# A two-layer graph network on one core: entries listed in three column bands, W1 multiplied in the stream, layer 2's gathers behind the stream

## The chip, the core and the metric

The kernel runs on one core of a Trainium2 chip. The metric is the device time of one execution in microseconds (us); lower is better. The core has five engines, each with its own order of instructions: TensorE (PE, matmuls), VectorE (DVE), ScalarE (ACT), GpSimd (POOL) and SyncE (SP, which only issues transfers here). They meet through semaphores, which the program sets out by hand: a wait in an engine's order holds everything behind it on that engine.

## The reference

There are 10000 nodes with 128 features. `adj` is a 10000 x 10000 float32 matrix with a full diagonal; off the diagonal an entry is non-zero with probability 0.0002, so a row has about two such entries.

```
h   = item @ W_item.T + b_item
x1  = layernorm(x  + relu(adj @ h + x @ W_user.T + b_user))
d   = sum(adj, axis=1) ** -0.5
out = layernorm(x1 + relu((d[:, None] * adj * d[None, :]) @ x1 @ W1))
```

## The kernel before

**Layer 0, the stream.** The matrix is read once, as 79 tiles of 128 rows, each in four pieces of 2500 columns (1.25 MB). SP issues the loads into two full row buffers, which are eight pieces. For each piece ACT takes the sign (L688) into one of four sign buffers, and PE "folds" it (L522): five matmuls of 128 x 500 with powers of two pack the twenty column blocks of a row into one number for each of 500 positions. From the folded tile DVE reads the places of the non-zeros of each row and lists them. Off-diagonal entries of a tile stand in a list, 128 to a chunk. POOL fetches their values from `adj` (L444) and the item rows (L448) by indirect transfers, called gathers here, three of each per tile. DVE builds a scatter matrix M (128 x 128, the entry's value at its row) for each chunk (L897, in layer 2 L1032), and PE sums M x rows (L557) and M x ones (L560, the row sums). ACT copies x's transpose (L715, from L551) and the aggregate (L717, L718), and PE projects both with the weights (L569 to L571). The rest is a residual and a layernorm on DVE. The scaled x1 is stored to `y_scratch` by ACT's queue (L734). The steps of one tile are spread over seven iterations (LAG), so that at any time each engine works at different steps of different tiles.

**Between the layers.** A counter of faults (rows with more entries than slots, or lists that ran over) is read by every engine; if it isn't zero, a dense branch computes everything again from the matrix. It isn't taken with these inputs.

**Layer 2.** Each tile needs rows of `y_scratch` for its listed entries. POOL adds a turn (L469) and gathers two chunks per tile (L475); a third chunk, for what spills over the 256, is shared by four tiles (L471). So there are 158 + 20 = 178 gathers. SP loads the tile's own rows, PE sums over M (L596), multiplies with W1 (L604), and DVE and ACT do residual and layernorm. All of it comes after the stream.

The order of everything is written out by hand, in one loop per engine.

Of the kernel before, what the change touches and what calls it, by code (L numbers as in the profile page):

```python
# [15 lines left out]
GROUP = 4  # L16
# [4 lines left out]
RING = 4  # L21
LAG = 7
LAG2 = 7
# [4 lines left out]
def gnn_kernel(nc, x, adj, item, W_item, b_item, W_user, b_user, W1, out):  # L28

# [20 lines left out]
    NE = CH * P  # L50
    OWN = (CH - 1) * P
    GROUPS = -(-NT // GROUP)
    XT = 8
    XG = -(-NT // XT)
    RING2 = 2 * GROUP
    NF = 2 + SLOTS
    assert CW * NB == N and NB % PIECES == 0 and NB <= 24 and CW <= 512
# [5 lines left out]
    with ExitStack() as ctx:  # L63
# [13 lines left out]
        sgn = [sb(f"sgn{b}", [P, PIECES]) for b in range(2)]  # L77
        pow2 = sb("pow2", [P, NB, P], BF16)
        ident = sb("ident", [P, P])
        before = sb("before", [P, P])  # L80
        shift = sb("shift", [P, P])
        delta = sb("delta", [P, P])
        iota_i = sb("iota_i", [P, NE], I32)
        iota_e = sb("iota_e", [P, NE])
        entry_no = sb("entry_no", [P, CH])
        halves = sb("halves", [P, SLOTS])
# [9 lines left out]
        junk16 = sb("junk16", [P, SLOTS])  # L96
        rowcodes = [sb(f"rowcodes{b}", [P, 1 + SLOTS]) for b in range(2)]
        lowest = sb("lowest", [P, 1])
        sgnsum = sb("sgnsum", [P, 1])
        bad = sb("bad", [P, 1])  # L100
        most = sb("most", [P, 1])
        steps_m = sb("steps_m", [P, NE])
# [3 lines left out]
        code = sb("code", [P, CH])  # L106
        col = sb("col", [P, CH])
        jix = [sb(f"jix{b}", [P, CH], U32) for b in range(RING)]
# [4 lines left out]
        jall = sb("jall", [P, GROUPS * GROUP * CH])  # L113
        jshared = sb("jshared", [P, GROUPS])
        jixs = [sb(f"jixs{b}", [P, 1], U32) for b in range(2)]
        Gs = [sb(f"Gs{b}", [P, P]) for b in range(2)]
        ones_m = sb("ones_m", [P, P])
        spill = [sb(f"spill{b}", [P, 1]) for b in range(GROUP + 1)]
        over = sb("over", [P, 1])
        entry_pos = sb("entry_pos", [P, CH])  # L120
# [93 lines left out]
        s2_var = sem("variance2_ready")  # L214
        s2_std = sem("std2_ready")
        s2_n = sem("norm2_steps")
        s2_o = [sem(f"out_ready{b}") for b in range(2)]
        s2_ost = [sem(f"out_stored{b}") for b in range(2)]


# [939 lines left out]
```

## Time and profile before

| | us |
|---|---|
| median of 3 runs | 1409.75 (1409.29 to 1410.82) |
| the profiled execution, its time | 1409.86 |
| the profiled execution, its span | 1408.3 |
| busy in the span: PE, DVE | 1058.5 (75%), 1084.3 (77%) |
| busy in the span: ACT, POOL | 864.2 (61%), 688.8 (49%) |

The profile is of one execution. Its span runs from the first to the last recorded instruction, and the execution's own time is a little longer than the span. Busy shares are averages over two stages: the stream takes some 1115 us, what is left some 293.

### The profile page before, as it was taken

Reading aid. Unit: us, or ns where it says so; the run is one execution under the profiler, and the core shown is the slowest. Engines: PE = TensorE matmul, PEld = TensorE weight load, DVE = VectorE, ACT = ScalarE, POOL = GpSimd, SP = SyncE. Lnnn points to the kernel's source line nnn. Section 1 sums busy time; section 2 is a strip of 40 time slices with the busy share of each in tenths; the row PEclk is TensorE's granted clock in tenths of the full one; section 3 lists DMA queues with packets and bytes.
Section 4 is the critical chain, followed back from the end, with each engine's and each line's share of the span. In section 5 each row is a group of like instructions: output and inputs, shape, how many; then the busy total and the mean of one; then the engine's idle time right before and its main releaser. Section 6 shows DMA issues by size and latency. Waiting matters only on the chain.

```text
span 1408.3 us, 21855 instructions
## 1 busy us (share of the span) xinstructions
PE 1058.5 (75%) x5297; PEld 692.5 (49%) x5297; DVE 1084.3 (77%) x5980; ACT 864.2 (61%) x1268; POOL 688.8 (49%) x918
## 2 busy tenths in 40 slices
PE   3788888877788878877878778878777857656565
PEld 1345455445454545544545545545444546555554
DVE  3578788878888878878878878887887666777775
ACT  6677677777767767768767767777775412222221
POOL 1344444444434444535443544444444348888884
PEclk9577778888878878879888889787987676787876
DMA  9999999999999999999999999999998013333332
GB/s 377 389 410 409 353 408 411 350 412 408 375 397 410 357 396 409 397 378 410 408 344 410 409 359 410 409 381 410 407 410 284 19 29 85 96 95 94 93 97 60
DMA packets 131897, 449.47 MB, mean 319 GB/s; under 512 B 35866, under 2 KB 86296, under 8 KB 91765
## 3 DMA queue, kind: packets, MB, share of 16 engines
q1 hardware_dynamic: 77108, 410.50, 73.0%
q0 software_dynamic: 20864, 22.14, 6.4%
q10 hardware_dynamic: 33792, 15.38, 3.8%
q8 instruction: 45, 0.74, 0.2%
q14 instruction: 88, 0.71, 0.1%
HBM read 442.92 MB, written 10.24 MB: 322 GB/s over the span
## 4 chain that ended last, share of the span: by engine, by line
DMA 45%; SPq 13%; POOL 12%; PE 12%; issue 11%; ACT 4%; DVE 2%; ACTq 0%; POOLq 0%; DVEq 0%
DMA adj_rows<-in_adj_dram 43%; POOL G L475 9%; SPq L341 8%; SPq L316 4%; ACT signs L688 4%; PE bank L522 3%; PE bank L557 3%; PE bank L560 3%; DMA feat<-in_x_dram 2%; PE bank L546 1%; POOL Gs L471 1%; POOL vix L469 1%; PE bank L596 1%; DMA G<-y_scratch,jix 1%; PE bank L551 0%
## 5 line engine op out<-in xcount | busy, mean ns | idle before, releaser
L688 ACT ACTIVATE signs<-adj_rows 128x2500 bf16<-128x2500 f32 (+1 forms) x316 | 720.9, 2281 | 144.1 <-DMA adj_rows<-in_adj_dram 141.1
L522 PE MATMUL bank<-signs,pow 128*128 128x500 bf16 (+1 forms) x1580 | 466.0, 434 | 217.6 <-ACT signs L688 215.7
L522 PEld LDWEIGHTS bank<-signs,pow 128*128 128x128 bf16 (+1 forms) x1580 | 144.3, 107 | 454.3 <-ACT signs L688 211.9
L448 POOL DMA_INDIRECT G<-in_L_gnn_item_feat_dram,jix x237 | 238.2, 1005 | 72.2 <-issue 72.2
L444 POOL DMA_INDIRECT vraw<-in_adj_dram,vix x237 | 225.8, 953 | 74.2 <-issue 74.1
L438 POOL TENSOR_TENSOR vix<-rel,tile_base 128x3 uint32<-128x3 uint32 x79 | 14.7, 186 | 492.6 <-DVE rel L946 460.1
L596 PE MATMUL bank<-M,G 128*128 128x128 f32 x474 | 116.1, 370 | 92.8 <-DMA G<-y_scratch,jix 53.2
L475 POOL DMA_INDIRECT G<-y_scratch,jix x158 | 152.9, 968 | 40.0 <-issue 31.0
L596 PEld LDWEIGHTS bank<-M,G 128*128 128x128 f32 x474 | 93.2, 265 | 107.6 <-issue 57.9
L557 PE MATMUL bank<-M,G 128*128 128x128 f32 x632 | 118.6, 351 | 0.0
L717 ACT COPY aggT<-bank 128x128 f32<-128x128 f32 x79 | 20.9, 265 | 154.7 <-PE bank L560 154.7
L557 PEld LDWEIGHTS bank<-M,G 128*128 128x128 f32 x632 | 114.4, 269 | 0.0
L560 PE MATMUL bank<-M,ones_col 128*1 128x128 f32 x632 | 110.1, 333 | 0.0
L546 PEld LDWEIGHTS bank<-fields,steps_m 128*128 128x128 f32 x474 | 92.8, 264 | 24.8 <-issue 10.6
L765 ACT ACTIVATE sq<-mv 128x1 f32<-128x1 f32 x79 | 16.0, 203 | 134.0 <-DVE mv L1066 131.1
L546 PE MATMUL bank<-fields,steps_m 128*128 128x18 f32 x474 | 81.6, 305 | 5.6 <-DVE steps_m L909 5.6
L1032 DVE TENSOR_SCALAR M<-iota_e,rall,vall 128x128 f32<-128x128 f32 x237 | 82.3, 350 | 2.1 <-PE bank L596 2.1
L954 DVE SCALAR_TENSOR_TENSOR res<-bank,feat 128x128 f32<-128x128 f32 x79 | 22.7, 287 | 73.3 <-PE bank L571 73.3
L560 PEld LDWEIGHTS bank<-M,ones_col 128*1 128x1 f32 x632 | 55.8, 98 | 39.7 <-issue 9.2
L1040 DVE TENSOR_SCALAR zs<-bank,dinv 128x128 f32<-128x128 f32 x79 | 27.5, 349 | 59.8 <-PE bank L604 59.3
L838 DVE TENSOR_REDUCE lowest<-bank 128x1 f32<-128x500 f32 x79 | 53.6, 678 | 18.8 <-PE bank L522 15.6
L897 DVE TENSOR_SCALAR M<-iota_e,rall,vall 128x128 f32<-128x128 f32 x237 | 67.4, 341 | 0.0
(145 smaller groups left out, 1922.5 us busy)
## 6 DMA issues: line engine op xcount, KB each, us to landing
adj_rows<-in_adj_dram SPq DMA_DIRECT2D x312, 1250.0 KB, 24.0
G<-in_L_gnn_item_feat_dram ACTq DMA_DIRECT2D x78, 64.0 KB, 7.8
y_scratch<-y ACTq DMA_DIRECT2D x78, 64.0 KB
G<-y_scratch SPq DMA_DIRECT2D x78, 64.0 KB
out_dram<-y ACTq DMA_DIRECT2D x78, 64.0 KB
feat<-in_x_dram SPq DMA_DIRECT2D x9, 512.0 KB, 25.7
vraw<-in_adj_dram,vix POOLq DMA_INDIRECT x237, 5.9
G<-in_L_gnn_item_feat_dram,jix POOLq DMA_INDIRECT x237, 6.0
```

What stands on the lines that cost most here:

```text
L341: sp.dma_start(xall[:, t0:t1, :], x[t0 * P:t1 * P, :].rearrange("(b p) d -> p b d", p=P)).then_inc(s_x[g % 2], 16)
L444: pool.indirect_dma_start(vraw[pp][:, q:q + 1], None, adj_flat, bass.IndirectOffsetOnAxis(ap=vix[pp][:, q:q + 1], axis=0)).then_inc(s_vg[p ...
L448: pool.indirect_dma_start(G[pp][:, q, :], None, item, bass.IndirectOffsetOnAxis(ap=jix[pp][:, q:q + 1], axis=0), bounds_check=N - 1, oob_i ...
L475: pool.indirect_dma_start(G[pp][:, q, :], None, y_dram, bass.IndirectOffsetOnAxis(ap=jix[pp][:, q:q + 1], axis=0)).then_inc(s2_G[pp], 16)
L522: last = nc.tensor.matmul(psM[pp][:, 0:CW], pow2[0:n, blk, :], signs[p][0:n, j * CW:(j + 1) * CW], start=(blk == 0), stop=(blk == NB - 1))
L546: last = nc.tensor.matmul(psF4[:, q, :], steps_m[:, q * P:(q + 1) * P], fields[p2_2][:, :], start=True, stop=True)
L557: nc.tensor.matmul(psA[:, 0:P], G[pp][:, q, :], M[p2][:, q, :], start=(q == 0), stop=(q == CH))
L560: last = nc.tensor.matmul(psA[0:1, P:2 * P], ones_col[:, :], M[p2][:, q, :], start=(q == 0), stop=(q == CH))
L596: last = nc.tensor.matmul(psA2[p2][:, 0:P], rows[q], M[p2][:, q, :], start=(q == 0), stop=(q == CH))
L688: nc.scalar.activation(signs[p][0:n, :], adj_rows[b][0:n, p * PW:(p + 1) * PW], ACT.Sign, accum_out=sgn[b][0:n, p:p + 1]).then_inc(s_sign[ ...
L897: last = nc.vector.tensor_scalar(M[p2][:, q, :], iota_e[:, 0:P], rall[:, bass.ds(t * CH + q, 1)], vall[:, bass.ds(t * CH + q, 1)], ALU.is_ ...
L1032: ins = nc.vector.tensor_scalar(M[p2][:, q, :], iota_e[:, 0:P], rall[:, bass.ds(t * CH + q, 1)], vall[:, bass.ds(t * CH + q, 1)], ALU.is_e ...
```

## The change

- Entries of a tile are listed in three bands of columns, one chunk of 128 for each band (a third of the tiles' columns each; q = 0 is the highest band). Per tile and band there is one list, kept in SBUF for both layers (`jall`, `rall`, `vall`).
- x1 is transposed (L629), multiplied with W1 (L634) and scaled (L1037) while the stream runs. The result stays in SBUF (`zacc`), and is stored to `y_dram` by ACT (L783).
- The matrix is loaded into a ring of 7 pieces, and signs go into a ring of 3.
- Layer 2 has 3 x 79 = 237 gathers with a bounds check (L482). `early` gives those that are issued between the tiles: none while the stream runs (EARLY = 0), up to four (LATE = 4) in each iteration behind it, from bands 2 and 1. That makes 32; the other 205 wait until the last tile's y is stored. Own rows come from `zacc` by a matmul with the identity.
- Layer 2 starts without a wait for the counter of faults, which is read at the end.
- PE's and ACT's orders in an iteration are written anew.

```diff
-GROUP = 4
-RING = 4
-LAG = 7
-LAG2 = 7
+RING = 3
+ADJ_RING = 7
+SIGN_RING = 3
+EARLY = 0
+LATE = 4
+GRING = 8
+MRING = 4
...
-        adj_rows = [sb(f"adj_rows{b}", [P, N]) for b in range(2)]
-        feat = sb("feat", [P, NT, C])
-        xall = feat[:, :, 0:D]
-        signs = [sb(f"signs{p}", [P, PW], BF16) for p in range(PIECES)]
+        arena = sb("arena", [P, A_END])
+        piece = [arena[:, s * PW:(s + 1) * PW] for s in range(ADJ_RING)]
...
+        signs = [sb(f"signs{s}", [P, PW], BF16) for s in range(SIGN_RING)]
...
+    early = []
+    listed_chunks = set()
+    for i in range(ITERS - 1):
+        room = EARLY if i < NT else LATE
+        now = []
+        for q in (2, 1):
+            for t in range(NT):
+                if len(now) < room and (t, q) not in listed_chunks and t <= i - 8 and LAST_TILE[q] <= i - 8:
+                    now.append((t, q))
+                    listed_chunks.add((t, q))
+        early.append(now)
...
-                for p in range(PIECES):
-                    sp.wait_ge(s_sign[p], 2 * k + b - 1 if not isinstance(k, int) or k else 0)
-                    sp.dma_start(adj_rows[b][0:n, p * PW:(p + 1) * PW],
-                                 adj[bass.ds(r0, n), p * PW:(p + 1) * PW]).then_inc(s_adj[b][p], 16)
+            def load(t):
+                n = height(t)
+                for p in range(PIECES):
+                    k = PIECES * t + p
+                    if k >= ADJ_RING:
+                        j = k - ADJ_RING
+                        sp.wait_ge(s_sign[j % PIECES], j // PIECES + 1)
+                    sp.dma_start(piece[k % ADJ_RING][0:n, :],
+                                 adj[rows(t), p * PW:(p + 1) * PW]).then_inc(s_adj[k % ADJ_RING], 16)
...
-                        pool.wait_ge(s2_agg, t - (RING - 1) if not isinstance(t, int) else max(t - (RING - 1), 0))
-                        pool.wait_ge(s2_jix, t + 1)
-                        pool.wait_ge(s2_turn, t)
-                        pool.tensor_tensor(vix[pp][:, :], ring_step[:, :], ring_step[:, :], ALU.add).then_inc(s2_turn, 1)
-                        if pp == 0:
-                            pool.indirect_dma_start(Gs[g2][:, :], None, y_dram,
-                                                    bass.IndirectOffsetOnAxis(ap=jixs[g2][:, 0:1], axis=0)
-                                                    ).then_inc(s2_Gs[g2], 16)
-                        for q in range(CH - 1):
-                            pool.indirect_dma_start(G[pp][:, q, :], None, y_dram,
-                                                    bass.IndirectOffsetOnAxis(ap=jix[pp][:, q:q + 1], axis=0)
-                                                    ).then_inc(s2_G[pp], 16)
+            def gather_y(c):
+                t, q = order[c]
+                known = min((LAST_TILE[q] + 1) * P, N)
+                pool.wait_ge(s_L2, max(c - (GRING - 1), 0))
+                pool.indirect_dma_start(G2[c % GRING][:, :], None, y_dram[0:known, :],
+                                        bass.IndirectOffsetOnAxis(ap=jall[:, t * CH + q:t * CH + q + 1], axis=0),
+                                        bounds_check=known - 1, oob_is_err=False).then_inc(s_G2[c % GRING], 16)
...
+            for i in range(ITERS):
+                for t, q in early[i]:
...
+                    gather_y(chunk_of[t, q])
...
+            wait_stored(NT - 1)
+            for c in range(NEARLY, NT * CH):
+                gather_y(c)
...
-                        rows = [G[pp][:, q, :] for q in range(CH - 1)] + [Gs[g2][:, :], G[pp][:, CH, :]]
-                        for q in range(CH + 1):
-                            last = nc.tensor.matmul(psA2[p2][:, 0:P], rows[q], M[p2][:, q, :],
-                                                    start=(q == 0), stop=(q == CH))
-                        last.then_inc(s2_agg, 1)
...
-                        nc.tensor.matmul(psZ2[p2][:, 0:D], aggT2[p2][:, :], W1sb[:, :],
-                                         start=True, stop=True).then_inc(s2_z, 1)
+            for t in range(NT):
+                pe.wait_ge(s_acc, NEARLY)
...
+                pe.wait_ge(s_u, max(t - (len(psL2) - 1), 0))
+                nc.tensor.matmul(psL2[t % len(psL2)], ident[:, :], zacc[:, t, :], start=True, stop=False)
+                for c in (chunk_of[c] for c in rest_of[t]):
+                    pe.wait_ge(s_M2, c + 1)
+                    pe.wait_ge(s_G2[c % GRING], 16 * (c // GRING + 1))
+                    nc.tensor.matmul(psL2[t % len(psL2)], M2[c % MRING][:, :], G2[c % GRING][:, :],
+                                     start=False, stop=(c == last_chunk[t])).then_inc(s_L2, 1)
...
+            def scale_y(t):
+                dve.wait_ge(s_W1, t + 1)
+                nc.vector.tensor_scalar(zacc[:, t, :], psW, scales[:, t, 0:1], None, ALU.mult).then_inc(s_y, 1)
...
+            def scatter2(c):
+                t, q = order[c]
+                at = t * CH + q
+                dve.wait_ge(s_L2, max(c - (MRING - 1), 0))
+                nc.vector.tensor_scalar(M2[c % MRING][:, :], iota_e[:, :], rall[:, at:at + 1], vall[:, at:at + 1],
+                                        ALU.is_equal, ALU.mult).then_inc(s_M2, 1)
...
-            act.wait_ge(s_flag, 1)
-            faults = act.value_load(flag[0:1, 0:1], min_val=0, max_val=1 << 20)
-            with act.If(faults == 0):
+            act.wait_ge(s_flag, 1)
+            faults = act.value_load(flag[0:1, 0:1], min_val=0, max_val=1 << 20)
+            with act.If(faults == 0):
+                act.wait_ge(s_flag, 1)
```

**ScalarE.** One iteration in the stream, from the sign of piece 0 of a tile to that of the next tile. `signs_foldedN` is TensorE's fold of piece N, which frees the sign buffer (of the same piece a tile back before, of three pieces back after); `adj_landed` is the piece's load, and `aggregate_transposed`, `x_transposed` and `x1_transposed` are transposes on TensorE. Before:

```order
L688 ACTIVATE signs,sgn<-adj_rows 128x2500 [waits signs_folded0,row_codes_ready,adj_landed10]
L688 ACTIVATE signs,sgn<-adj_rows 128x2500 [waits signs_folded1,adj_landed11]
L709 COPY xs<-feat 128x128 [waits x_transposed,weightsT_copied]
L688 ACTIVATE signs,sgn<-adj_rows 128x2500 [waits signs_folded2,adj_landed12]
L715 COPY xT<-bank 128x128 [waits z_ready,x_transposed]
L717 COPY aggT<-bank 128x128 [waits aggregate_ready]
L718 COPY rs<-bank 1x128
L688 ACTIVATE signs,sgn<-adj_rows 128x2500 [waits signs_folded3,adj_landed13]
L725 ACTIVATE sq<-mv 128x2 [waits variance_ready,norm_steps]
L730 DMA G<-in_L_gnn_item_feat_dram 128x128 [waits aggregate_ready]
L734 DMA y_scratch<-y 128x128 [waits y_ready0]
L688 ACTIVATE signs,sgn<-adj_rows 128x2500 [waits signs_folded0,row_codes_ready,adj_landed00]
```

After:

```order
L774 ACTIVATE signs,sgn_all<-arena 128x2500 [waits signs_folded1,adj_landed1]
L807 ACTIVATE sq<-agg 128x2 [waits x1_ready,variance_ready]
L783 DMA y_scratch<-arena 128x128 [waits y_stored2,y_ready]
L793 COPY aggT<-bank 128x128 [waits z_ready,aggregate_transposed]
L794 COPY rs<-bank 1x128
L774 ACTIVATE signs,sgn_all<-arena 128x2500 [waits signs_folded2,adj_landed2]
L820 COPY xT<-bank 128x128 [waits z_ready,x1_transposed,x_transposed]
L824 COPY x1T<-bank 128x128 [waits x1_multiplied]
L774 ACTIVATE signs,sgn_all<-arena 128x2500 [waits signs_folded3,adj_landed3]
L788 DMA own<-in_L_gnn_item_feat_dram 128x128 [waits aggregate_with_diagonal]
L774 ACTIVATE signs,sgn_all<-arena 128x2500 [waits signs_folded0,adj_landed4]
L774 ACTIVATE signs,sgn_all<-arena 128x2500 [waits signs_folded1,adj_landed5]
```

Before, the two copies that wait for TensorE stand together, behind the sign of piece 2. After, one pair stands between the signs of pieces 0 and 1 (L793, L794), the other between those of pieces 1 and 2 (L820, L824).

**TensorE.** The same stretch of an iteration; L522 and L568 are the folds, `signs_written0` to `3` are ScalarE's signs of pieces 0 to 3. Before:

```order
L522 MATMUL bank<-signs,pow 128x500 [waits signs_written0,masks_read0]
L522 MATMUL bank<-signs,pow 128x500 x4
L522 MATMUL bank<-signs,pow 128x500 [waits signs_written1]
L522 MATMUL bank<-signs,pow 128x500 x4
L546 MATMUL bank<-fields,steps_m 128x18 [waits row_steps_ready]
L546 MATMUL bank<-fields,steps_m 128x18 x2
L551 MATMUL bank<-ident,xs 128x128 [waits x_tile_copied]
L557 MATMUL bank<-M,G 128x128 [waits rows_gathered1,own_rows_landed1,scatter_ready]
L557 MATMUL bank<-M,G 128x128 x3
L560 MATMUL bank<-M,ones_col 1x128 x4
L522 MATMUL bank<-signs,pow 128x500 [waits signs_written2]
L522 MATMUL bank<-signs,pow 128x500 x4
```

After:

```order
L568 MATMUL bank<-signs,pow 128x500 [waits masks_read,signs_written0]
L568 MATMUL bank<-signs,pow 128x500 x4
L613 MATMUL bank<-ident,agg 128x128 [waits xT_copied,x1T_copied,aggregateT_copied,aggregate_with_diagonal]
L614 MATMUL bank<-ident,agg 1x128
L568 MATMUL bank<-signs,pow 128x500 [waits signs_written1]
L568 MATMUL bank<-signs,pow 128x500 x4
L587 MATMUL bank<-fields,steps_m 128x20 [waits row_steps_ready]
L587 MATMUL bank<-fields,steps_m 128x20 x2
L606 MATMUL bank<-ident,arena 128x128 [waits x1T_copied,aggregateT_copied,xT_copied]
L629 MATMUL bank<-ident,arena 128x128 [waits aggregateT_copied,xT_copied,x1T_copied,x1_ready]
L596 MATMUL bank<-G,M 128x129 [waits aggregate_with_diagonal,rows_gathered0,scatter_ready]
L596 MATMUL bank<-G,M 128x129 x2
```

The transposes of the aggregate (L613, L614) now stand behind the fold of piece 0, and those of x and x1 (L606, L629) behind the fold of piece 1 and the field products. The sums over the gathered rows (L596, before L557 and L560) are three instead of eight.

**GpSimd.** The end of the program. Before, a stretch in the middle of layer 2, `jix` and `jixs` being lists of row numbers:

```order
L469 TENSOR_TENSOR vix<-ring_step 128x3
L471 DMA Gs<-y_scratch,jixs 128x128
L475 DMA G<-y_scratch,jix 128x128 x2
L469 TENSOR_TENSOR vix<-ring_step 128x3
L475 DMA G<-y_scratch,jix 128x128 x2
L469 TENSOR_TENSOR vix<-ring_step 128x3
L475 DMA G<-y_scratch,jix 128x128 x2
L469 TENSOR_TENSOR vix<-ring_step 128x3
```

After, the last two iterations behind the stream and what follows them:

```order
L511 DMA vraw<-in_adj_dram,vix 128x1 x3
L515 DMA G<-in_L_gnn_item_feat_dram,jall 128x128 x3
L482 DMA Gy<-y_scratch,jall 128x128 x4
L505 TENSOR_TENSOR vix<-rel,tile_base 128x3
L508 TENSOR_TENSOR tile_base<-tile_base,ring_step 128x3
L511 DMA vraw<-in_adj_dram,vix 128x1 x3
L515 DMA G<-in_L_gnn_item_feat_dram,jall 128x128 x3
L482 DMA Gy<-y_scratch,jall 128x128 x229
```

Before, an addition stands ahead of every two or three gathers. After, four gathers stand ahead of a tile's value and item gathers, and the rest follow with nothing between them (the 229 are 24 of the 32, from the last six iterations, and the 205).

## Rows read from the trace of the kernel before

**Rows 1.** Busy time by stretch: from, to, length, engines' busy time, granted clock, DMA share, GB/s.

```profile
core 0: us, PE busy (x) PEld busy (x) DVE busy (x) ACT busy (x) POOL busy (x), PEclk, DMA share, GB/s
100.00:1000.00 900.00, 726.80 (x3675) 446.51 (x3673) 744.26 (x4071) 658.90 (x839) 403.07 (x517) 0.82 0.99 393
1157.60:1390.20 232.60, 143.84 (x762) 129.65 (x763) 162.24 (x927) 52.50 (x228) 188.11 (x255) 0.73 0.38 93
```

**Rows 2.** The chain that ended last, shares by engine.

```profile
DMA 45%; SPq 13%; POOL 12%; PE 12%; issue 11%; ACT 4%; DVE 2%; ACTq 0%; POOLq 0%; DVEq 0%
```

**Rows 3.** Waits of ScalarE, 100 to 1060 us: total, times, longest.

```profile
ACT aggT L717 <- PE bank L560: 131.6, 67, 3.2
...
ACT signs L688 <- DMA adj_rows<-in_adj_dram: 113.3, 123, 2.8
```

**Rows 4.** Timeline of ScalarE: start, duration, line, operation, idle time before it.

```profile
34.30 2.29 ACT L688 ACTIVATE signs<-adj_rows 128x2500 bf16<-128x2500 f32 x1 [3.09 <-DMA adj_rows<-in_adj_dram]
...
699.32 2.28 ACT L688 ACTIVATE signs<-adj_rows 128x2500 bf16<-128x2500 f32 x1
...
701.69 2.27 ACT L688 ACTIVATE signs<-adj_rows 128x2500 bf16<-128x2500 f32 x1
...
704.27 2.29 ACT L688 ACTIVATE signs<-adj_rows 128x2500 bf16<-128x2500 f32 x1 [0.21 <-DMA adj_rows<-in_adj_dram]
...
729.96 0.27 ACT L717 COPY aggT<-bank 128x128 f32<-128x128 f32 x1 [1.95 <-PE bank L560]
...
730.27 2.28 ACT L688 ACTIVATE signs<-adj_rows 128x2500 bf16<-128x2500 f32 x1
...
1077.29 2.29 ACT L688 ACTIVATE signs<-adj_rows 128x2500 bf16<-128x2500 f32 x1 [0.44 <-DMA adj_rows<-in_adj_dram]
...
1112.73 2.28 ACT L688 ACTIVATE signs<-adj_rows 16x2500 bf16<-16x2500 f32 x1
```

**Rows 5.** Timeline of TensorE behind one fold, full granted clock.

```profile
706.70 1.23 PE L522 MATMUL bank<-signs,pow 128*128 128x500 bf16 x5 [1.28 <-ACT signs L688]
707.77 0.74 PE L546 MATMUL bank<-fields,steps_m 128*128 128x18 f32 x6
708.36 0.31 PE L551 MATMUL bank<-ident,xs 128*128 128x128 f32 x1
708.50 1.06 PE L557 MATMUL bank<-M,G 128*128 128x128 f32 x8
709.49 1.03 PE L560 MATMUL bank<-M,ones_col 128*1 128x128 f32 x8
```

**Rows 6.** Timeline of TensorE in a stretch of lower granted clock.

```profile
719.79 2.24 PE L522 MATMUL bank<-signs,pow 128*128 128x500 bf16 x5 [2.87 <-ACT signs L688]
...
723.05 2.27 PE L522 MATMUL bank<-signs,pow 128*128 128x500 bf16 x5 [1.01 <-ACT signs L688]
725.11 1.31 PE L546 MATMUL bank<-fields,steps_m 128*128 128x18 f32 x6
726.25 0.45 PE L551 MATMUL bank<-ident,xs 128*128 128x128 f32 x1
726.50 1.91 PE L557 MATMUL bank<-M,G 128*128 128x128 f32 x8
```

**Rows 7.** Timeline of GpSimd: item gathers (L448), then gathers of layer 2.

```profile
1067.32 1.02 POOL L448 DMA_INDIRECT G<-in_L_gnn_item_feat_dram,jix  x1 [0.30 <-issue]
...
1069.95 1.00 POOL L448 DMA_INDIRECT G<-in_L_gnn_item_feat_dram,jix  x1 [0.30 <-issue]
...
1158.35 0.96 POOL L471 DMA_INDIRECT Gs<-y_scratch,jixs  x1 [0.49 <-issue]
1159.62 0.95 POOL L475 DMA_INDIRECT G<-y_scratch,jix  x1 [0.30 <-issue]
...
1391.73 0.94 POOL L475 DMA_INDIRECT G<-y_scratch,jix  x1 [0.30 <-issue]
```

**Rows 8.** The gathers of L475 in layer 2: ns min/median/max, first, last.

```profile
L475 POOL DMA_INDIRECT G<-y_scratch,jix x158: 940/947/1271, 1159.6 to 1391.7; - x158
```

**Rows 9.** Costliest groups of the page: a scatter matrix on VectorE.

```profile
L1032 DVE TENSOR_SCALAR M<-iota_e,rall,vall 128x128 f32<-128x128 f32 x237 | 82.3, 350 | 2.1 <-PE bank L596 2.1
```

More of the change, by code:

```diff
@@ L214, in gnn_kernel @@
[L214 to L218, printed above, removed]
         GB = 4
@@ new lines, in _, with wait_stored @@
+            seen = -1
+            def wait_stored(t):
+                for b in range(RING):
+                    last = t - (t - b) % RING
+                    if last >= 0:
+                        pool.wait_ge(s_yst[b], stored(last))
+            for i in range(ITERS):
+                for t, q in early[i]:
+                    if LAST_TILE[q] > seen:
+                        seen = LAST_TILE[q]
+                        wait_stored(seen)
+                    gather_y(chunk_of[t, q])
+                t = i - 2
@@ L575, in _ @@
-            iterations(pe, body, LAG)
-            pe.wait_ge(s_fin, 1)
-            nc.tensor.matmul(psS[0:1, 0:1], bad[:, :], ones_col[:, :], start=True, stop=True).then_inc(s_flagp, 1)
+                pe.wait_ge(s_sign[p], t + 1)
+                if p == 0:
+                    pe.wait_ge(s_mread, max(t - 1, 0))
+                src = signs[(PIECES * t + p) % SIGN_RING]
+                for j in range(BPP):
+                    blk = p * BPP + j
+                    last = nc.tensor.matmul(psM[t % 2][:, 0:CW], pow2[0:n, blk, :], src[0:n, j * CW:(j + 1) * CW],
+                                            start=(blk == 0), stop=(blk == NB - 1))
@@ new lines, in entry_fields, with aggregate @@
+            def entry_fields(t):
+                pe.wait_ge(s_steps, t + 1)
+                for q in range(CH):
+                    last = nc.tensor.matmul(psF4[:, q, :], steps_m[:, q, :], fields[t % 2][:, :], start=True, stop=True)
+                last.then_inc(s_fld, 1)
+            def aggregate(t):
+                r = t % RING
+                pe.wait_ge(s_M, t + 1)
+                pe.wait_ge(s_G[r], 16 * CH * (t // RING + 1))
+                pe.wait_ge(s_aggv, t)
+                for q in range(CH):
+                    last = nc.tensor.matmul(psG, M[t % 2][:, q, :], G[r][:, q, :],
+                                            start=(q == 0), stop=(q == CH - 1))
+                last.then_inc(s_agg, 1)
@@ L741, in _ @@
+            for b in range(nnorm, len(batches)):
+                normalize(b)
             act.wait_ge(s_flag, 1)
@@ L997, in _ @@
+            for b in range(nnorm, len(batches)):
+                norm2(b)
             dve.wait_ge(s_flag, 1)
```

1078 lines of the change are left out of this document (574 added, 504 removed).

## The prediction

> **What bounds the kernel now.** I read the busy times by stretch first. From 100 to 1000 us the 16 DMA engines are busy 0.99 of the time and move 393 GB/s, while no engine is busy for more than 83% [rows 1]: this is the stage in which the adjacency streams past, and the stream sets its pace. The chain that ended last agrees, with DMA as its largest part at 45% [rows 2]. The waits say how much slack stood behind the stream. ScalarE (ACT) waited for adjacency pieces 123 times, 113.3 us in all, but also 131.6 us for TensorE, 67 times, ahead of the copy of the aggregate [rows 3]. So ACT had one wait for TensorE in each tile, 131.6/67 = 1.96 us of it, and still had time over. The pace comes from ACT's own records: tile 2 begins at 34.30 and tile 77 at 1077.29, so a tile takes (1077.29 - 34.30)/75 = 13.9 us, and the last sign ends at 1112.73 + 2.28 = 1115.0 [rows 4].
>
> The second stage is layer 2. From 1157.6 on GpSimd (POOL) is busy 188.11 of 232.60 us (81%), and DMA only 0.38 [rows 1]. The records show what POOL does: one gather after another, 1.27 us from the start of one to the next (1158.35 to 1159.62) [rows 7], of which 0.947 us is the median gather itself [rows 8]. The last begins at 1391.73 and takes 0.94, and the span ends at 1408.3, 15.6 us on. The profiled execution took 1409.86, 1.56 us more than its span; the median of the runs is 1409.75, so a sum made against this execution needs no shift.
>
> **Stage one: the bytes stay, ACT's loop changes.** The four pieces per tile are loaded as before, so DMA still asks for 13.9 us per tile. What moves is the place of ACT's waits. Before, signs 0, 1 and 2 of a tile follow each other, and the one wait, ahead of sign 3, is for sums behind the fold of piece 1: sign 2 is made meanwhile. After, ACT waits twice, each time for a step behind the fold of the sign it has just made: the copy of the transposed aggregate waits for a transpose behind the fold of piece 0, and the copy of the transposed x and x1 waits for transposes behind the fold of piece 1. ACT makes a sign, hands it to TensorE, waits for fold and transpose, copies, and only then makes the next. Neither half can overlap the other.
>
> At full clock, from the rows: start of a sign to the start of the next, 2.37 us (699.32 to 701.69); start of a sign to the start of its fold, 2.43 (704.27 to 706.70); fold to the next product, 1.07; three small field products, 0.59 (707.77 to 708.36); a transpose, 0.14 (708.36 to 708.50), or 0.31 where its end is waited for; two of the eight row-sum products stand in for the small one beside the transposed aggregate, 1.03 x 2/8 = 0.25; from the first of two copies to the next sign, 0.31 (729.96 to 730.27) [rows 4, 5]. The loop is then:
> - signs 3 and 0 up to sign 1: 2.37 + 2.43 + 1.07 + 0.14 + 0.25 + 0.31 = 6.57;
> - sign 1 up to sign 2: 2.43 + 1.07 + 0.59 + 0.14 + 0.31 + 0.31 = 4.85;
> - sign 2 to sign 3: 2.37.
>
> That is 13.8 us, just at DMA's 13.9. At the half clock the same steps are longer: fold to next 2.06 (723.05 to 725.11), field products 1.14, transposes 0.25 and 0.45 [rows 6]. Now the backlog counts too: behind sign 3 TensorE has its fold, the W1 product (0.46, as one transpose) and five small offset products (5/3 of 1.14 = 1.90) before the fold of sign 0. So 2.43 + 2.06 + 0.46 + 1.90 + 2.06 + 0.25 + 0.46 + 0.31 = 9.93, then 2.43 + 2.06 + 1.14 + 0.25 + 0.45 + 0.31 = 6.64, and 2.37: 18.9 us. The granted clock of the stream is 0.82 [rows 1], which between levels 0.5 and 1 means 0.36 of the time at the half. Tiles per microsecond average, so a tile takes 1/(0.64/13.8 + 0.36/18.9) = 15.3 us. The bounds are the two ends that DMA and the half clock give, 13.9 and 18.9; I stay at 15.3 because the kernel before, whose TensorE did similar folds and also waited for signs, was granted 0.82. VectorE (DVE) was busy 744.26/900 x 13.9 = 11.5 us per tile [rows 1], and its work per tile changes by a few operations of 0.35 us [rows 9], so below 15.3 it hides. The added stores of y and the matmul with W1 hide there too; without that cover W1 and the scaling would cost 0.25 + 0.35 = 0.6 us a tile.
>
> With the full loop on from tile 6, at 34.30 + 4 x 13.9 = 89.9, the last sign ends at 89.9 + 73 x 15.3 = 1206.8, 91.8 later than now.
>
> **The drain.** Now 43.3 us lie between the last sign's end and the first gather of layer 2 (1115.0 to 1158.35) [rows 4, 7]. In after, no gather of layer 2 runs in the stream; up to four are issued in each iteration behind it, 32 in all, and the other 205 wait until tile 78's y is stored. Four of them stand ahead of tile 78's own gathers on POOL, 4 x 1.315 = 5.3 (1.315 is half of 1067.32 to 1069.95, two bounds-checked gathers of item rows) [rows 7]. DVE gets four scatter matrices and four additions per iteration, 8 x 0.35 = 2.8 [rows 9], ahead of tile 78's steps in three iterations: 8.4. Transposing, copying and scaling x1 adds about 1.1 (0.45 + 0.31 + 0.35). Sum 58.1. The lower bound is 43.3 (all hidden), the upper 75 (the DVE operations delay twice as many iterations).
>
> **Layer 2's gathers.** Before there are 178: two per tile and one per four tiles. After there are 3 x 79 = 237, 205 of them after the drain. They carry a bounds check, so I take 1.315 instead of 1.27: 205 x 1.315 = 269.6. The bounds of the pitch are 0.947 (gathers back to back, no gap) and 1.271 + 0.30, the longest gather here with its gap, 1.57. POOL's additions between them (0.2 us each) go, but those lay in the gap anyway. W1, the load of own rows and the second transposing go from the end; they were hidden behind POOL, so this pays only in the tail, 15.6 now: I take 12, bounds 10 and 16.
>
> **Sum.** 1206.8 + 58.1 + 269.6 + 12 + 1.6 = 1548 us.
>
> **Rivals.**
> A. The stream stays at DMA's pace: the transposes slip in while the clock is full, and 13.8 fits under 13.9. For it: the close numbers, and ACT's slack of 113.3 us. Against it: the half-clock stretches. The last sign is then at 89.9 + 73 x 13.9 = 1104.6, and the time 1104.6 + 58.1 + 269.6 + 12 + 1.6 = 1446.
> B. The clock falls because TensorE now waits more. A fold after 2.87 us of idle took 2.24 us where one took 1.23 [rows 5, 6]. With half the time at the half clock a tile takes 16.0 (1599 us), with three quarters 17.3 (1694), always 18.9 (1811). The Trainium skill, page "TensorE: Matmul & The Clock Gate", section "Loop structure matters more than you think", says that waits between bursts of matmuls make TensorE run slow; by it this rival would be the likely one. The trace agrees for the 2.87 us of idle above. Against the rival: the waits added are of 1 to 2.5 us, and before, with waits as long, the clock was 0.82.
> C. The other side: the stream stays at 13.9 and the gathers, with no additions on POOL between them, go back to back at 0.947. With the drain as now, 1104.6 + 43.3 + 205 x 0.947 + 12 + 1.6 = 1356. It decides when the pitch is below (1409.9 - 1104.6 - 58.1 - 13.6)/205 = 1.14. Against it: item gathers, too, that follow each other with nothing between them, show a gap of 0.30 us [rows 7].
> D. DVE's scatter matrices get in POOL's way, and each gather takes the longest seen, 1271 ns, not 947: 205 x 0.324 = 66 more, 1614. The Trainium skill, page "SBUF — State Buffer", section "SBUF: two separate sides", has this as a trap: GpSimd can't write descriptors while certain DVE operations run. Against it: DVE was busy 162.24 of 232.60 us beside these gathers [rows 1], and their median stayed at 947 [rows 8].
> E. A band of a tile has over 128 entries, and the dense branch streams the adjacency again, over 2000 us more. Against it: 256 entries per tile are some 85 per band.
>
> **Chances.** The forecast 0.65 (its own range 1480 to 1640), A 0.18, B above 1640 0.08, C 0.05, D 0.03, E 0.01. The measurement tells about 0.2% from no change. Only C is faster, 0.04, or about the same, 0.01; all else is slower, 0.95. The range from 1430 to 1640 leaves out B, C, E and the low edge of A.
>
> **What would show it.** In the profile after: pieces no longer waited for by ACT; instead waits of ACT for TensorE of about 1.6 us at the aggregate's copy and 2.4 at x's, in every tile; DMA below 0.95 in the stream; a tile in 15.3 us; 205 gathers 1.31 us apart, the first about 58 us behind the last sign; the end 12 us behind the last. Wrong it is if ACT still waits for pieces (A), if the granted clock is near 0.6 (B), or if gathers are under 1.14 us apart (C).

## The result

The changed kernel takes 1884.12 us (median of 4 runs, 1884.02 to 1884.26), the kernel before 1409.52 beside it: 1.337 times as long, 95% interval 1.335 to 1.340. The forecast was 1548 with a range of 1430 to 1640; the direction held, the size did not.

The stream holds nearly all of it. The row of the stretch from 100 to 1000 us (columns as in [rows 1]) after the change:

```profile
100.00:1000.00 900.00, 700.29 (x2495) 430.34 (x2494) 454.37 (x2470) 461.54 (x593) 281.96 (x363) 0.57 0.76 280
```

DMA is no longer the bound: 0.76 busy, where it was 0.99, and 280 GB/s instead of 393. No engine is busy for more than 78%. And the granted clock of TensorE is 0.57, where it was 0.82 [rows 1]. The page's slices, each a fortieth of the span in tenths, show when this began:

```profile
PEclk8655555556566565655666555566565556555555
DMA  9987677777777777777787787787777401122111
```

Only the first slice has the clock high (8); DMA stays full for two and then falls to 6 and 7, as the steps of the pipeline fill. The waits of ScalarE (ACT) over the whole span (total, times, longest) say what took DMA's place:

```profile
ACT aggT L793 <- PE bank L614: 407.0, 76, 6.3
...
ACT xT L820 <- PE bank L606: 259.0, 79, 4.3
...
ACT signs L774 <- DMA arena<-in_adj_dram: 11.9, 10, 2.9
```

They answer to [rows 3], which has 100 to 1060 us alone. Waits for adjacency pieces are gone but for 10, and in each tile ACT waits at both pairs of copies for TensorE. ACT's timeline shows one tile (columns as in [rows 4]), and its last sign:

```profile
717.66 0.27 ACT L793 COPY aggT<-bank 128x128 f32<-128x128 f32 x1 [6.01 <-PE bank L614]
...
717.98 2.28 ACT L774 ACTIVATE signs<-arena 128x2500 bf16<-128x2500 f32 x1
...
724.36 0.27 ACT L820 COPY xT<-bank 128x128 f32<-128x128 f32 x1 [4.00 <-PE bank L606]
...
724.68 2.30 ACT L774 ACTIVATE signs<-arena 128x2500 bf16<-128x2500 f32 x1
...
726.96 2.29 ACT L774 ACTIVATE signs<-arena 128x2500 bf16<-128x2500 f32 x1
...
...
1533.62 2.27 ACT L774 ACTIVATE signs<-arena 16x2500 bf16<-16x2500 f32 x1
```

TensorE's timeline over the same stretch, a little longer than one tile:

```profile
720.41 2.27 PE L568 MATMUL bank<-signs,pow 128*128 128x500 bf16 x5 [2.79 <-ACT signs L774]
722.47 1.31 PE L587 MATMUL bank<-fields,steps_m 128*128 128x20 f32 x6
...
724.07 1.50 PE L596 MATMUL bank<-G,M 128*128 128x129 f32 x6
727.12 2.27 PE L568 MATMUL bank<-signs,pow 128*128 128x500 bf16 x5 [1.55 <-ACT signs L774]
729.32 0.79 PE L620 MATMUL bank<-bias,rs 2*128 2x128 f32 x2
...
731.05 2.29 PE L568 MATMUL bank<-signs,pow 128*128 128x500 bf16 x5
733.14 0.64 PE L634 MATMUL bank<-W1sb,x1T 128*128 128x128 f32 x2
...
735.56 2.25 PE L568 MATMUL bank<-signs,pow 128*128 128x500 bf16 x5
...
737.95 0.59 PE L614 MATMUL bank<-ident,agg 128*1 128x128 f32 x2
741.32 2.27 PE L568 MATMUL bank<-signs,pow 128*128 128x500 bf16 x5 [2.78 <-ACT signs L774]
```

Here every fold takes 2.25 to 2.29 us, as in [rows 6]; all is at the half clock. A tile goes from 720.41 to 741.32, 20.9 us, in which TensorE idles twice for ACT, 1.55 and 2.78 us. Not every tile is that long: tiles with a part at full clock take 19.8 or 17.3. From tile 6 (91.21) to tile 77 (1494.25) the mean is 19.76 us. The last sign ends at 1533.62 + 2.27 = 1535.9, where it was 1115.0 [rows 4].

Behind the stream POOL's timeline is one line of gathers:

```profile
1572.51 1.00 POOL L482 DMA_INDIRECT Gy<-y_scratch,jall  x1 [0.30 <-issue]
1573.81 1.00 POOL L482 DMA_INDIRECT Gy<-y_scratch,jall  x1 [0.30 <-issue]
...
1603.77 1.00 POOL L482 DMA_INDIRECT Gy<-y_scratch,jall  x1 [0.30 <-issue]
...
1870.72 1.00 POOL L482 DMA_INDIRECT Gy<-y_scratch,jall  x1 [0.30 <-issue]
```

From 1572.51 on nothing comes between them: 24 of the 32, then the 205, the first of these at 1603.77 and the last ending at 1871.7. To compare with [rows 7], that makes (1870.72 - 1572.51)/228 = 1.31 us from one to the next, and 10.4 us from the last to the end of the span.

### The profile page after: what moved, and what is told of

Its sections match the earlier page's. It is cut to its first block and busy times, and to the rows that moved or that the text cites. A ratio compares the mean times of both kernels' runs of the same rounds, so it can differ in the third digit from the quotient of the medians.

```text
span 1882.1 us, 20471 instructions
## 1 busy us (share of the span) xinstructions
PE 1414.0 (75%) x4983; PEld 892.3 (47%) x4983; DVE 948.9 (50%) x4914; ACT 868.9 (46%) x1210; POOL 736.8 (39%) x907
## 5 line engine op out<-in xcount | busy, mean ns | idle before, releaser
L568 PE MATMUL bank<-signs,pow 128*128 128x500 bf16 (+1 forms) x1580 | 647.5, 568 | 336.7 <-ACT signs L774 336.1
L774 ACT ACTIVATE signs<-arena 128x2500 bf16<-128x2500 f32 (+1 forms) x316 | 719.8, 2286 | 11.9 <-DMA arena<-in_adj_dram 11.9
L568 PEld LDWEIGHTS bank<-signs,pow 128*128 128x128 bf16 (+1 forms) x1580 | 197.7, 138 | 628.7 <-ACT signs L774 401.4
L482 POOL DMA_INDIRECT Gy<-y_scratch,jall x237 | 237.7, 1003 | 72.2 <-issue 68.5
L515 POOL DMA_INDIRECT G<-in_L_gnn_item_feat_dram,jall x237 | 237.2, 1001 | 72.2 <-issue 72.2
L691 PE MATMUL bank<-Gy,My 128*128 128x128 f32 x410 | 151.3, 480 | 82.5 <-DMA Gy<-y_scratch,jall 57.8
L793 ACT COPY aggT<-bank 128x128 f32<-128x128 f32 x79 | 21.0, 266 | 411.8 <-PE bank L614 407.0
L691 PEld LDWEIGHTS bank<-Gy,My 128*128 128x128 f32 x410 | 102.2, 312 | 130.3 <-DVE My L1045 107.1
L820 ACT COPY xT<-bank 128x128 f32<-128x128 f32 x79 | 21.1, 267 | 259.0 <-PE bank L606 259.0
L596 PE MATMUL bank<-G,M 128*128 128x129 f32 x474 | 117.9, 420 | 0.0
L596 PEld LDWEIGHTS bank<-G,M 128*128 128x128 f32 x474 | 110.7, 333 | 0.0
L587 PE MATMUL bank<-fields,steps_m 128*128 128x20 f32 x474 | 100.1, 350 | 0.0
L1007 DVE TENSOR_SCALAR M<-iota_e,rall,vall 128x128 f32<-128x128 f32 x237 | 67.8, 343 | 2.9
```

The source lines that it names most:

```text
L482: pool.indirect_dma_start(G2[c % GRING][:, :], None, y_dram[0:known, :], bass.IndirectOffsetOnAxis(ap=jall[:, t * CH + q:t * CH + q + 1], ...
L515: pool.indirect_dma_start(G[r][:, q, 0:D], None, item, bass.IndirectOffsetOnAxis(ap=jall[:, t * CH + q:t * CH + q + 1], axis=0), bounds_ch ...
L568: last = nc.tensor.matmul(psM[t % 2][:, 0:CW], pow2[0:n, blk, :], src[0:n, j * CW:(j + 1) * CW], start=(blk == 0), stop=(blk == NB - 1))
L587: last = nc.tensor.matmul(psF4[:, q, :], steps_m[:, q, :], fields[t % 2][:, :], start=True, stop=True)
L596: last = nc.tensor.matmul(psG, M[t % 2][:, q, :], G[r][:, q, :], start=(q == 0), stop=(q == CH - 1))
L691: nc.tensor.matmul(psL2[t % len(psL2)], M2[c % MRING][:, :], G2[c % GRING][:, :], start=False, stop=(c == last_chunk[t])).then_inc(s_L2, 1)
```

## The experiments

The theory was: ACT waits twice a tile behind the fold of the sign it has just made, TensorE idles meanwhile, the granted clock falls, and at the half clock the loop of the two engines takes up to 20.9 us a tile. Rival 1: the clock is low whatever TensorE waits for. Rival 2: the smaller rings hold the stream. Time beside each run is its median; the kernel before took 1408.8 to 1409.0 beside them.

**Both pairs of copies one sign later.** On ACT, `copy_agg` goes behind sign 1 and the copies of x and x1 behind sign 2:

```diff
                 if live(i):
                     sign(i, 0)
...
-                if live(i - 5):
-                    copy_agg(i - 5)
                 if live(i):
                     sign(i, 1)
+                if live(i - 5):
+                    copy_agg(i - 5)
+                if live(i):
+                    sign(i, 2)
                 if live(i - 4) or live(i - 6):
...
-                if live(i):
-                    sign(i, 2)
```

> The changed kernel with ACT's two pairs of copies one sign later (aggregate's transpose behind sign 1, x's and x1's behind sign 2); nothing else differs. Theory: ACT waits twice a tile behind the fold of the sign it has just made, TensorE then idles 2.8 + 1.55 us a tile, the granted clock stays at 0.57 and a tile takes up to 20.9 us. Here the copies' transposes are ready by the time ACT comes to them, so the clock rises to 0.75 or more, a tile takes 13.9 to 14.5 us, DMA is over 0.95 busy, and the time is 1455 to 1500 us. Rival 1 (the clock is low whatever TensorE waits for): TensorE's own work at the half clock, 20.9 - 4.3 = 16.6 us a tile, is then the pace, with the clock at most 0.6, 1650 us or more. Rival 2 (the smaller rings of pieces and signs hold the stream): little changes, above 1800 us.

Measured: 1461.8 us, 1.038 times before (1.035 to 1.041). The stream's stretch, and ACT's waits from 100 to 1060 us:

```profile
100.00:1000.00 900.00, 675.01 (x3552) 423.12 (x3551) 639.34 (x3478) 660.57 (x837) 402.77 (x517) 0.88 0.99 391
```

```profile
ACT signs L774 <- DMA arena<-in_adj_dram: 231.7, 250, 4.5
...
ACT aggT L793 <- PE bank L614: 6.5, 6, 1.5
```

DMA is full again, ACT waits for pieces 250 times and at the aggregate's copy 6 times, and the clock is 0.88. A tile takes 13.95 us. Two places in ACT's order hold 422 of the 475 us. Both rivals fall. TensorE's waits for signs did not become less (234.1 us from 100 to 1060, against 213.0 in the changed kernel); the last part comes back to that.

**Unused matmuls in the idle times.** Orders and waits stay as in the changed kernel; TensorE gets eight matmuls per tile whose result nobody reads:

```diff
+            def fill(i, n):
+                for blk in range(n if live(i) else 0):
+                    nc.tensor.matmul(bank[7][:, :], pow2[:, blk, :],
+                                     pow2[:, 8:12, :].rearrange("p b c -> p (b c)"), start=True, stop=True)
...
                     transpose_agg(i - 5)
+                fill(i, 5)
                 if live(i):
                     fold(i, 1)
...
+                fill(i, 3)
                 if live(i):
                     fold(i, 2)
```

> The changed kernel with eight matmuls per tile that compute nothing used (128 x 512 of constants into a bank that is idle in the stream): five ahead of the fold of piece 1 and three ahead of the fold of piece 2, where TensorE waits for ACT. All waits and orders stay. Theory: TensorE no longer idles, the granted clock rises above 0.8, and the same loop of waits runs at its full-clock length: 13.9 to 15 us a tile, 1455 to 1545 us in all, though TensorE does more. Rivals 1 and 2: the clock stays near 0.57, a tile takes 20.9 us or more, 1884 us or more.

Measured: 1477.7 us, 1.049 times before (1.046 to 1.052).

```profile
100.00:1000.00 900.00, 710.16 (x3987) 420.04 (x3985) 625.92 (x3432) 634.31 (x822) 393.89 (x506) 0.97 0.98 387
```

ACT's waits from 100 to 1060 us are the copies' alone; the view has none for pieces:

```profile
ACT xT L827 <- PE bank L606: 152.2, 68, 2.5
ACT aggT L800 <- PE bank L614: 130.2, 67, 3.2
```

TensorE does more, ACT waits at both copies as before, and the kernel is 406 us faster: the clock is 0.97. This is the run that parts the waits from the clock. Five tiles of six take 13.9 us, the sixth about 15.6, 14.2 in the mean. So the loop of waits at full clock is 13.9 us, and the lost time was the clock's. One part of the expectation failed: TensorE still idles, 1.60 and 1.53 us in most tiles.

**Only the aggregate's copy later.** The first half of the first diff alone.

> The changed kernel with only the copy of the aggregate's transpose one sign later (behind sign 1); the copies of x and x1 stay between signs 1 and 2. Theory: the idle time of 2.8 us ahead of the fold of piece 1 goes, that of 1.55 us ahead of the fold of piece 2 stays. At the half clock a tile takes 20.9 - 2.8 = 18.1 us, at full clock DMA's 13.9; the clock lies between 0.57 and 0.8, and the time between 1460 and 1690 us, above that with both copies later. Rival 1: clock 0.57, 18.1 us a tile, 1760 us or more. Rival 2: above 1800.

Measured: 1461.9 us, 1.038 times before (1.035 to 1.041).

```profile
100.00:1000.00 900.00, 701.76 (x3537) 437.11 (x3537) 635.94 (x3471) 654.37 (x839) 403.20 (x518) 0.84 0.99 392
```

One of the two copies is enough. The clock is 0.84, above the 0.8 that was expected at most, and a tile takes 13.99 us. The theory's ordering missed here: this was to lie above the run with both copies later, and it is the same, as both are at DMA's pace (0.99).

**The fold moved in the kernel before.** There TensorE now folds piece 2 ahead of the field products and sums:

```diff
-                    fold(t0, p0, (0, 1))
+                    fold(t0, p0, (0, 1, 2))
...
-                if live(t0):
-                    fold(t0, p0, (2,))
```

> The kernel before with one thing moved: TensorE folds piece 2 ahead of the field products, x's transpose and the sums, instead of behind them. ACT's copies between signs 2 and 3 then wait behind the fold of the sign just made, as in the changed kernel, once a tile; rings, bands and layer 2 are those of before. The loop of ACT and TensorE is then 13.6 us at full clock and 17.1 at the half clock, by the durations of the kernel before. Theory: TensorE idles ahead of the fold of piece 3, the granted clock of the stream falls from 0.82 to under 0.75, and a tile takes 15 to 17 us: 1480 to 1640 us in all. Rival 1 (idle time doesn't move the clock): the clock stays at about 0.82, 14.9 us a tile at most, 1410 to 1485 us. Rival 2 (rings): about 1410 us.

Measured: 1417.4 us, 1.007 times before (1.004 to 1.010).

```profile
100.00:1000.00 900.00, 689.80 (x3685) 409.62 (x3683) 749.63 (x4076) 649.00 (x839) 400.31 (x513) 0.89 0.99 392
```

```profile
ACT xT L713 <- PE bank L551: 148.3, 69, 3.7
ACT aggT L715 <- PE bank L560: 112.6, 69, 3.1
...
ACT signs L686 <- DMA adj_rows<-in_adj_dram: 4.5, 8, 0.8
```

The expectation failed. ACT now waits for TensorE at both copies of each tile (148.3 and 112.6 us over 69 tiles) and next to never for pieces; the pace is the loop's, 13.7 us in most tiles, as worked out for full clock. But the clock did not fall; it is 0.89. The time lies in the range of rival 1. A wait behind a fresh fold alone doesn't bring the clock down.

**Unused matmuls for tiles 0 to 39 only.** The fill as above, with `range(n if 0 <= i < 40 else 0)`.

> As the run with eight unused matmuls per tile, but only for tiles 0 to 39; from tile 40 on TensorE has the orders and the work of the changed kernel. Theory: at the half clock the loop of ACT and TensorE stretches to 20.9 us and leaves TensorE idle twice a tile, so a fall of the clock keeps itself up; the run with fill shows short falls about every sixth tile, so after the fill ends the next fall locks. Tiles 6 to 39 take 14.2 us, those from about 46 on 19.8 to 20.9 with a clock under 0.62; in all about 1478 + 35 x 5.6 = 1670 us (1640 to 1700). Rival (the low clock comes from how the stream starts, and would hold once it is high): 14 us to the end, at most 1480 us.

Measured: 1676.3 us, 1.189 times before (1.185 to 1.193). Two stretches of the one run, while the fill is there and after it:

```profile
100.00:560.00 460.00, 360.55 (x2043) 213.13 (x2043) 320.09 (x1759) 326.07 (x423) 202.41 (x260) 0.97 0.99 392
690.00:1290.00 600.00, 468.19 (x1670) 287.97 (x1669) 302.62 (x1647) 308.58 (x395) 189.82 (x244) 0.57 0.75 273
```

The clock is 0.97 and then 0.57, DMA 0.99 and 0.75; tiles take 13.9 us, every sixth some 15.5, and then 17.3 to 20.9. The expectation held for the time and both stretches, and the rival falls. How soon the clock falls is seen in TensorE's folds around the last fill:

```profile
571.59 1.23 PE L568 MATMUL bank<-signs,pow 128*128 128x500 bf16 x5 [1.53 <-ACT signs L781]
...
576.18 1.22 PE L568 MATMUL bank<-signs,pow 128*128 128x500 bf16 x5
...
580.60 2.01 PE L568 MATMUL bank<-signs,pow 128*128 128x500 bf16 x5 [2.78 <-ACT signs L781]
...
587.05 2.27 PE L568 MATMUL bank<-signs,pow 128*128 128x500 bf16 x5 [1.55 <-ACT signs L781]
```

The last unused matmuls stand ahead of the fold at 571.59. The fold of piece 0 of tile 40 is still at full clock (576.18). That of piece 1, after 2.78 us of idle time, is already slow (2.01), and that of piece 2, after 1.55 more, is at the half clock (2.27). I had expected it to hold for some six tiles; it held for none. In this trace the structure of the tile brings it down at once, not a rare fall that locks.

**Early gathers alone.** The changed kernel with `EARLY = 3`: ACT as changed, up to three gathers of layer 2 per tile in the stream, and with them up to three sums on TensorE ahead of the fold of piece 2.

> The changed kernel with EARLY = 3 alone; ACT's copies stay where the change has them. Theory: the idle time of 2.8 us ahead of the fold of piece 1 stays in every tile, the sums of layer 2 fill the 1.55 us ahead of the fold of piece 2. If that leaves the clock at 0.57, tiles stay at about 20 us and only the gathers are saved, 1884 - 144 = 1740 us (1700 to 1800); if these sums are enough to bring the clock up, the tiles from 33 on go to 14 us, 1490 to 1560. Rival 1 (the clock is low whatever TensorE waits for): 1740 or more.

Measured: 1570.1 us, 1.114 times before (1.106 to 1.122). Three early gathers are due in tiles 33 to 44 and from 59 on, one in most tiles between, none before. Four stretches:

```profile
100.00:648.00 548.00, 426.21 (x1511) 261.24 (x1511) 275.45 (x1501) 280.60 (x360) 173.90 (x223) 0.56 0.76 280
669.00:841.00 172.00, 127.32 (x733) 87.01 (x733) 137.84 (x719) 119.83 (x155) 106.97 (x129) 0.92 0.96 371
874.00:1088.00 214.00, 170.99 (x626) 107.11 (x625) 115.18 (x616) 110.42 (x142) 80.70 (x100) 0.58 0.79 286
1110.00:1346.00 236.00, 181.60 (x976) 124.96 (x974) 181.67 (x960) 159.45 (x207) 146.05 (x175) 0.86 0.96 370
```

With none the clock is 0.56, with three (669 to 841) 0.92, with one (874 to 1088) 0.58, with three again 0.86; tiles take about 20, 14, 20 and 15 us. The 1490 to 1560 of the second case were missed by 10, as the tiles with one sum stay slow; rival 1 falls. Within one run the clock follows how many sums lie ahead of the fold of piece 2.

**The two halves of the fill apart.** Five unused matmuls ahead of the fold of piece 1 only, and three ahead of that of piece 2 only.

> The changed kernel with the five unused matmuls ahead of the fold of piece 1 only, in all tiles. Theory: the low clock keeps itself up only while both idle times of a tile stay (2.8 us ahead of the fold of piece 1, 1.55 us ahead of that of piece 2); here the longer one is filled, so the clock rises above 0.75 and tiles take 14 to 15 us, 1465 to 1540 us in all. Rival: any structural idle time behind a sign is enough to hold the clock low; about 20 us a tile, 1850 to 1900 us.

> The changed kernel with the three unused matmuls ahead of the fold of piece 2 only, in all tiles; the idle time of 2.8 us ahead of the fold of piece 1 stays. Theory: as with three sums of layer 2 per tile, which lie at the same place, the clock rises and tiles take 14 to 15 us, 1465 to 1540 us. Rival: the 2.8 us alone hold the clock at 0.57, about 20 us a tile, 1850 to 1900 us (the sums of layer 2 then did it by something else, as the gathers and scatter matrices that come with them).

Measured: 1685.3 us (1.196, 1.192 to 1.200) with the five, and 1513.0 us (1.074, 1.070 to 1.077) with the three. The granted clock from 100 to 1000 us is 0.77 and 0.87. The first expectation failed (the clock rose above 0.75, but the time lies between theory and rival), the second held. TensorE's folds over one tile with the five:

```profile
791.74 1.22 PE L568 MATMUL bank<-signs,pow 128*128 128x500 bf16 x5
...
796.16 1.23 PE L568 MATMUL bank<-signs,pow 128*128 128x500 bf16 x5 [1.60 <-ACT signs L780]
...
801.08 2.26 PE L568 MATMUL bank<-signs,pow 128*128 128x500 bf16 x5 [2.17 <-ACT signs L780]
...
808.71 1.22 PE L568 MATMUL bank<-signs,pow 128*128 128x500 bf16 x5
```

and with the three:

```profile
791.88 1.23 PE L568 MATMUL bank<-signs,pow 128*128 128x500 bf16 x5 [2.78 <-ACT signs L780]
...
796.79 1.23 PE L568 MATMUL bank<-signs,pow 128*128 128x500 bf16 x5 [1.53 <-ACT signs L780]
...
799.06 1.23 PE L568 MATMUL bank<-signs,pow 128*128 128x500 bf16 x5
```

With the five the clock falls anew in each tile: the fold after 1.60 us of idle is fast, the one after 2.17 more is slow, and the next fast fold is that of piece 0 of the next tile (808.71); a tile takes 17.0 us. With the three, a tile takes 14.7 us in the mean. The tile above, with 2.78 and 1.53 us of idle time as in the changed kernel and all folds fast, is one of 16 among 66 tiles between 100 and 1100 us. The next one shows what happens in the other 50 (L645 is the unused matmuls):

```profile
805.80 1.23 PE L568 MATMUL bank<-signs,pow 128*128 128x500 bf16 x5 [2.78 <-ACT signs L780]
...
809.22 1.49 PE L645 MATMUL bank<-pow 128*128 128x512 bf16 x3
...
810.98 1.23 PE L568 MATMUL bank<-signs,pow 128*128 128x500 bf16 x5 [0.27 <-ACT signs L780]
```

Behind the 2.78 us the clock falls here, too: the three take 1.49 us where they take 0.81 at full clock. TensorE thus reaches the fold of piece 2 with 0.27 us of idle time (0.27 to 0.78 in the 50 tiles), and the clock is back at the latest for the fold of piece 3, which is fast in every tile. With the five that fold is slow in 55 of 56 tiles, and in the changed kernel in all 47 of the same stretch. So three matmuls at the second place do more than five at the first, and in most tiles they do it by ending the slow part early and not by keeping the clock from falling. They do it without gathers and scatter matrices, the rival's doubt about the run before. Why the clock comes back at that place, these runs don't say.

**Both: copies later and early gathers.** The first diff, with `EARLY = 3` and with `EARLY = 4`.

> Both pairs of copies one sign later, and up to three gathers of layer 2 per tile in the stream (EARLY = 3): 111 of the 237 are then issued in the stream, 126 behind it. Theory: layer 2 lasts as long as POOL's gathers behind the stream, 1.30 us each, and POOL, busy 45% of the stream, has room for three more per tile. 111 x 1.30 = 144 us less than the 1462 of the same kernel with none, 1318 us; 1310 to 1345 with what the added sums and scatter matrices cost the stream. Rival: the added work takes TensorE or DVE over 13.9 us a tile and the stream lengthens by 1 us a tile over 45 tiles, 1365.

> Both pairs of copies one sign later, and up to four gathers of layer 2 per tile in the stream (EARLY = 4): 131 in the stream, 106 behind it. Theory: 131 x 1.30 = 171 us less than 1462, 1291 us; POOL then issues ten gathers a tile, 13.0 us and some 0.9 of additions, so tiles may reach 14 to 15 us where four are due: 1290 to 1330. Rival: POOL becomes the pace and the gain over three per tile is gone, 1320 or more.

Measured: 1342.3 us (0.952 times before, 0.950 to 0.954) and 1323.0 us (0.939, 0.937 to 0.941). Both are faster than before and than the changed kernel, and within the ranges expected, 24 and 32 us above the times worked out. With four the time lies in its rival's range as well, but the gain over three, 19 us, is not gone. The stream's later part with three, and with four:

```profile
700.00:1000.00 300.00, 233.33 (x1228) 148.89 (x1229) 224.68 (x1196) 213.22 (x272) 171.65 (x207) 0.85 0.98 382
```

```profile
700.00:1000.00 300.00, 233.49 (x1224) 148.88 (x1225) 227.38 (x1197) 211.57 (x268) 180.69 (x216) 0.84 0.98 382
```

DMA is 0.98 busy in both. The last sign ends at 1139.5 and 1144.7, some 30 us later than with no early gathers (1111.2), as the mean tile takes 14.4 us in both instead of 13.95; what added this was not tested. The gain is 111 and 131 gathers of 1.30 us that no longer stand behind the stream. For four, 1461.8 - 131 x 1.30 + 33.5 = 1325, against 1323.0 measured.

## Why the prediction was wrong

**What held.** The bytes did not change and the pace went from DMA to the loop of ACT and TensorE; ACT waits at both pairs of copies, though longer than the 1.6 and 2.4 us that were named (6.01 and 4.00 in the tile shown, at the half clock). The loop at full clock was worked out as 13.8 us, and is 13.9 where the unused matmuls hold the clock up. The gathers: 1.315 forecast, 1.31 measured; 205 of them in 269.6 forecast, 267.9 measured. The tail: 12, and 10.4.

**What failed is the step "I stay at 15.3 because the kernel before ... was granted 0.82".** The clock was carried over from a stream that works under other conditions. With 0.57 the same formula has 0.86 of the time at the half clock. **And the half-clock loop of 18.9 was too short**: 20.9 is measured. The step "behind sign 3 TensorE has its fold, the W1 product and five small offset products" left out the three projection products, which stand ahead of that fold. It starts at 731.05, 4.09 behind sign 3 (726.96) and not 2.43; that is 1.66 of the 2.0 missed. The part from sign 1 to sign 2 was right, 724.68 - 717.98 = 6.70 against 6.64. With both put in, 1/(0.14/13.9 + 0.86/20.9) = 19.5 us a tile, near the 19.76 measured. The loop's length alone, at the clock of 0.82, would have given 1/(0.64/13.8 + 0.36/20.9) = 15.72 instead of 15.29: 73 x 0.43 = 31 us more. The clock alone, with the loop of 18.9, would have given 1/(0.14/13.8 + 0.86/18.9) = 18.0: some 196 us more. The clock is the larger part of the miss.

By terms: last sign 1535.9 against 1206.8, 329.1 of the 336; drain 1603.77 - 1535.9 = 67.9 against 58.1, 9.8; gathers -1.7; tail -1.6; outside the span 2.0 against 1.6. The drain's mechanism was off, too. The 205 did not wait for tile 78's y: its store is issued at 1593.58, while POOL is busy until 1603.47 with the 24 gathers ahead of them, so the queue of POOL set their start. The prediction had four of the 32 on that path and left these 24 out.

Rival B was the one that happened, beyond its highest price of 1811, which rests on the same 18.9. Its chance of 0.08 was set against the evidence "before, with waits as long, the clock was 0.82". That compared the length of a single wait. What differs is the rest of the tile, by my reading; no run varied it in the kernel before. That kernel, with its eight sums per tile where the changed one has three, was granted 0.89 even when its loop had both waits (the fold moved). The Trainium skill, page "TensorE: Matmul & The Clock Gate", section "Loop structure matters more than you think", says that the loop nest decides whether matmuls stay warm; its bad case is a long wait ahead of every matmul. The runs agree that the loop decides: with the same work, and only ACT's copies moved, the clock is 0.57 or 0.88. The length of a wait doesn't tell the two apart: TensorE's longest for a sign, from 100 to 1060 us, is 2.8 us in the first and 4.0 in the second. I gave the sentence too little weight.

**Shown and not shown.** Shown: removing ACT's first wait, or unused matmuls in TensorE's idle places, or three more sums per tile each bring the clock up, and DMA to 0.96 or more; rings of 7 and 3 hold nothing; with the same orders and waits, 406 us came back with the clock. That the change costs 53 us even at DMA's pace (1461.8 against 1409) is shown too: with both copies later its last gather ends at 1447.9 where it was 1392.7, since 205 plus 24 gathers at 1.31 follow the stream instead of 178 at 1.32, additions between them counted. (The 1.27 of the prediction is the time between two gathers with no addition ahead of the second.)

Not shown is the middle of the theory, that the clock falls because TensorE idles more. Its waits for signs from 100 to 1060 us, and the granted clock there:

| | total us, times, longest us | clock |
|---|---|---|
| before | 185.9, 196, 3.3 | 0.83 |
| changed | 213.0, 98, 2.8 | 0.57 |
| both copies later | 234.1, 210, 4.0 | 0.88 |
| aggregate's copy later | 210.1, 134, 4.6 | 0.84 |
| eight unused matmuls | 202.7, 135, 1.8 | 0.97 |
| five, ahead of piece 1 | 204.4, 114, 2.5 | 0.77 |
| three, ahead of piece 2 | 224.2, 131, 2.8 | 0.87 |

TensorE waits 19 to 24% of the time in all of them. Neither the total nor the longest wait foretells the clock. By these runs it hangs on how waits and work follow each other in a tile; the rule for that stays open.

## What to carry to other kernels

A granted clock belongs to the loop that it was measured in: when a change makes two engines wait for each other, work out the loop at both levels of the clock, list every instruction that stands ahead of the awaited one in its queue, and take the lower level as a case with a real chance. Idle time added up over a stage doesn't foretell the clock. A copy that waits for a step behind the piece just handed over is best put one piece later: it was worth 422 us here, though the same kind of wait in the kernel before cost 0.7%. A few unused matmuls in the idle places tell in one run whether waits or the clock cost the time.

## What the hardware showed that was not expected

- With the same orders and waits the kernel took 1884 us at a clock of 0.57 and 1478 at 0.97; all that was added was eight unused matmuls per tile, so more work made it faster.
- With 19 to 24% of the time spent waiting for signs, TensorE's granted clock was anything from 0.57 to 0.97.
- The clock falls within one tile: with the last unused matmuls ahead of a fold at 571.59, the fold at 580.60 is slow.
- Bounds-checked gathers of 128 rows follow each other every 1.30 us in the changed kernel (median of all 237 is 997 ns, and a gap of 0.30), with DVE busy for 138.8 us of the 267 from 1603 to 1870 beside them; the longest took 1.156 us, so the locked-out gathers of rival D did not show.
